# Attention's one rule for the order of work becomes three written orders, one for each engine

### What does this kernel compute?

```python
xn = _layernorm(x)
q_lat = rmsnorm(xn @ q_a_w, q_a_norm_w)                # rank 192
kv_lat, k_pe = split(xn @ kv_a_w)                      # 64 and 64
idx_scores = einsum('bqn,bnqk->bqk', iw, relu(einsum('bqnd,bkd->bnqk', iq, ik)))
mask = top_k(idx_scores where causal, 128) & causal
scores = (q_nope . k_nope + rope(q_pe) . rope(k_pe)) * 192 ** -0.5
attn = softmax(where(mask, scores, -inf))              # 32 heads, 1024 x 1024
s = (attn @ v).reshape(b, 1024, 32 * 128) @ o_w
g = silu(xn @ W_base.T + b_base + mixture of 8 low-rank experts)
out = x + s * g
```

### What was edited?

The list of one rule goes. Each engine has a written list of its own: TensorE's, ScalarE's and VectorE's. All items, their instructions and their semaphores stay; the ring's banks now follow TensorE's list. A turned piece, a value product or a normalization may now stand anywhere in its engine's list. ScalarE's copy of the late queries and its rounding to the high part become two items. Before the first output product TensorE gets a wait for the last late queries' copy.

```diff
-def attention_plan():
-    chunks = [[n for n, c in enumerate(CHUNKS) if c[0] == i] for i in range(TILES)]
-    fill_at = {}
-    for k, b in enumerate(LATE_BATCHES):
-        for at, what in ((0, "pe"), (2, "c"), (3, "ph")):
-            fill_at.setdefault(at + 4 * k, []).append((what, b))
-    for k, pair in enumerate(range(EARLY_PAIRS, NPAIR)):
-        fill_at.setdefault(5 + 3 * k, []).append(("vo", pair))
-    for g in range(NGRP):
-        work = [("ot", g)] + [("f", g, j) for j in range(GH // 2) if g < NGRP - 1]
-        for at, w in zip((0, 1, 3, 5, 7), work):
-            fill_at.setdefault(NQ * (g + 1) + 1 + at, []).append(w)
-    def scores(i):
-        masks = [("m", m) for m, piece in enumerate(MASK_PIECES) if piece[0] == ORDER[i]] if i < NQ else []
-        return [("s", i)] + masks
-    plan = [w for k in (0, 1) for i in (0, 1) for w in scores(i) if (w[0] == "m") == k] + fill_at.pop(0)
-    for i in range(TILES + 1):
-        fill = fill_at.pop(i, [])
-        if i < TILES:
-            plan += [("t", n) for n in chunks[i]]
-        plan += fill[:1]
-        if i + 2 < TILES:
-            plan += scores(i + 2)
-        if i:
-            plan += [("av", n) for n in chunks[i - 1]]
-        plan += fill[1:]
-    for at in sorted(fill_at):
-        plan += fill_at[at]
-    return plan
-PLAN = attention_plan()
-RING = ("m", "t", "ot", "vo")
-RING_USES = [w for w in PLAN if w[0] in RING]
+def items(table):
+    return [(kind, *map(int, number)) for kind, *number in (item.split(".") for item in table.split())]
+PE_ORDER = items("""
+    rope.2 score.0 mask.0 mask.1 mask.2 mask.3 score.1 mask.4 mask.5 turn.0 latent.2 mask.6 score.2 turn.1 turn.2
+    value.0 score.3 mask.7 rope.3 score.4 turn.3 value.1 mask.8 value.2 mask.9 score.5 turn.4 mask.10 turn.5 value.3
+    score.6 score.7 turn.6 value.4 mask.11 value.5 turn.7 latent.3 turn.8 score.8 turn.9 value.6 score.9 score.10
+    value.7 turn.10 value.8 turn.11 vo.14 value.9 score.11 turn.12 turn.13 value.10 value.11 turn.14 score.12 join.0
+    value.12 score.13 value.13 turn.15 value.14 turn.16 turn.17 score.14 value.15 score.15 turn.18 value.16 turn.19
+    value.17 out.0.0 score.16 turn.20 value.18 score.17 turn.21 vo.15 value.19 value.20 out.0.1 turn.22 score.18
+    turn.23 turn.24 value.21 score.19 turn.25 out.0.2 value.22 value.23 turn.26 score.20 out.0.3 turn.27 join.1
+    score.21 value.24 turn.28 turn.29 value.25 value.26 turn.30 out.1.0 score.22 value.27 out.1.1 value.28 value.29
+    score.23 turn.31 turn.32 score.24 value.30 score.25 turn.33 turn.34 value.31 turn.35 score.26 value.32 score.27
+    value.33 turn.36 score.28 turn.37 value.34 turn.38 value.35 out.1.2 value.36 join.2 turn.39 score.29 turn.40
+    value.37 value.38 turn.41 out.1.3 turn.42 value.39 score.30 value.40 value.41 turn.43 score.31 turn.44 value.42
+    out.2.0 turn.45 value.43 turn.46 turn.47 value.44 out.2.1 value.45 out.2.2 value.46 value.47 join.3 out.2.3
+""")
+ACT_ORDER = items("""
+    mask.0 mask.1 exp.0 mask.2 mask.3 mask.4 mask.5 exp.1 turn.0 mask.6 latent.2 turn.1 exp.2 rope.2 turn.2 mask.7
+    high.2 turn.3 exp.3 mask.8 mask.9 turn.4 exp.4 turn.5 mask.10 exp.5 turn.6 rope.3 mask.11 turn.7 exp.6 turn.8
+    latent.3 exp.7 turn.9 high.3 turn.10 exp.8 exp.9 turn.11 vo.14 turn.12 exp.10 turn.13 exp.11 turn.14 join.0
...
+    turn.23 exp.18 turn.24 turn.25 turn.26 exp.19 turn.27 join.1 exp.20 turn.28 turn.29 exp.21 turn.30 exp.22
+    turn.31 turn.32 exp.23 turn.33 turn.34 exp.24 turn.35 exp.25 turn.36 exp.26 turn.37 turn.38 exp.27 join.2
+    turn.39 turn.40 exp.28 turn.41 exp.29 turn.42 turn.43 exp.30 turn.44 exp.31 turn.45 turn.46 turn.47 join.3
+""")
+DVE_ORDER = items("""
+    masked.0 rope.2 masked.1 low.0 masked.2 low.1 masked.3 norm.0 low.2 masked.4 low.3 norm.1 rope.3 masked.5 low.4
+    norm.2 low.5 masked.6 low.6 norm.3 masked.7 low.7 norm.4 masked.8 low.8 low.9 masked.9 norm.5 low.10 masked.10
+    norm.6 low.11 masked.11 low.12 norm.7 low.13 masked.12 norm.8 low.14 masked.13 norm.9 low.15 low.16 norm.10
...
+    masked.25 low.33 norm.21 low.34 masked.26 low.35 norm.22 low.36 masked.27 norm.23 low.37 low.38 masked.28
+    norm.24 masked.29 low.39 norm.25 low.40 low.41 norm.26 masked.30 low.42 norm.27 low.43 masked.31 norm.28 low.44
+    low.45 norm.29 low.46 low.47 norm.30 norm.31
+""")
+RING = [w for w in PE_ORDER if w[0] in ("mask", "turn", "join", "vo")]
...
+        BANK = {w: TBANK[use % len(TBANK)] for use, w in enumerate(RING)}
...
-            def ring_free(use):
+            def ring_free(w):
+                use = RING.index(w)
                 if use < len(TBANK):
-                    return
-                w = RING_USES[use - len(TBANK)]
-                if w[0] == "m":
-                    pe.wait_ge(s_mrepc, w[1] + 1)
-                elif w[0] == "t":
-                    pe.wait_ge(s_lo, w[1] + 1)
-                elif w[0] == "ot":
-                    pe.wait_ge(s_ot, 4 * w[1] + 4)
+                    return BANK[w]
+                kind, n = RING[use - len(TBANK)]
+                if kind == "mask":
+                    pe.wait_ge(s_mrepc, n + 1)
+                elif kind == "turn":
+                    pe.wait_ge(s_lo, n + 1)
+                elif kind == "join":
+                    pe.wait_ge(s_ot, 4 * n + 4)
                 else:
-                    pe.wait_ge(s_voc, w[1] + 1)
-            use = 0
-            for w in PLAN:
-                if w[0] in RING:
-                    ring_free(use)
-                    bank = TBANK[use % len(TBANK)]
-                    use += 1
-                if w[0] == "m":
+                    pe.wait_ge(s_voc, n + 1)
+                return BANK[w]
+            for w in PE_ORDER:
```

### What did one profiled run look like?

How to read it: one execution, slowest core, us unless ns; L and a number is a source line. 1 busy time by engine, 2 the same in 40 slices (tenths; PEclk the granted TensorE clock), 3 DMA queues, 4 the chain that set the end, 5 groups by cost and what they waited for, 6 DMA issues and landing times.

```text
span 212.3 us, 4100 instructions; the slowest of 8 cores (206.2 to 212.3 us)
## 1 busy us (share of the span) xinstructions
PE 182.5 (86%) x1461; PEld 139.9 (66%) x1461; DVE 155.9 (73%) x365; ACT 130.7 (62%) x286; POOL 49.3 (23%) x54
## 2 busy tenths in 40 slices
PE   0277899999999999889777979988998999989874
PEld 0145459988899999523146867966786777767552
DVE  2685556249999999999966537668899687768643
ACT  2137522248891777898846797897575766666410
POOL 8000000000000814998913346280000000000000
PEclk9999999999999999999979999999999999999979
DMA  6996998979970299450940000000000000000001
GB/s 171 205 331 175 342 363 305 316 249 304 293 281 15 65 308 311 129 230 14 268 166 2 0 3 2 0 3 0 3 2 3 0 3 2 0 3 0 5 0 49
DMA packets 6964, 26.11 MB, mean 123 GB/s; under 512 B 1184, under 2 KB 1824, under 8 KB 5792
## 3 DMA queue, kind: packets, MB, share of 16 engines
q1 hardware_dynamic: 6944, 25.84, 38.1%
HBM read 25.58 MB, written 0.26 MB: 122 GB/s over the span
## 4 chain that ended last, share of the span: by engine, by line
PE 58%; ACT 16%; DMA 8%; issue 8%; DVE 7%; SPq 1%; ACTq 0%
PE ps L929 51%; PE ps L1170 6%; DMA wearly<-in_wown 5%; ACT treg L629 4%; DMA spare<-in_vow 4%; ACT treg L469 4%; DVE treg L895 2%; ACT pairw L469 2%; DVE Sm L870 2%; ACT Qh L469 2%; ACT treg L585 1%; DVE wearly L903 1%; DVE On L879 1%; ACT cf L469 1%; ACT xreg L469 1%
## 5 line engine op out<-in xcount | busy, mean ns | idle before, releaser
L469 ACT ACTIVATE treg<-ps 128x384 f16<-128x384 f32 (+4 forms) x56 | 26.1, 504 | 20.1 <-PE ps L1170 19.4
L870 DVE CUSTOM_DVE_ANT_0 Sm<-ps,xreg 128x128 f32<-128x128 f32 (+7 forms) x32 | 24.2, 755 | 14.0 <-ACT xreg L469 10.1
L895 DVE TENSOR_TENSOR treg<-ps,treg 128x384 f16<-128x384 f32 (+3 forms) x48 | 25.1, 551 | 8.5 <-ACT treg L469 8.4
L629 ACT ACTIVATE treg<-Sm,nmax 128x128 f32<-128x128 f32 (+7 forms) x32 | 24.8, 775 | 3.7 <-DVE nmax L870 3.5
L1170 PE MATMUL ps<-ident,treg 128*128 128x128 f32 x144 | 22.0, 280 | 3.6 <-ACT treg L629 3.2
L929 PE MATMUL ps<-KTh,Qh 128*128 128x512 f32 (+3 forms) x48 | 20.8, 434 | 0.2 <-ACT ireg L590 0.2
L929 PE MATMUL ps<-ireg,pairw 128*128 128x512 f32 (+1 forms) x40 | 18.0, 569 | 2.8 <-ACT pairw L469 1.8
L842 DVE MAX8 top<-acc 128x8 f32<-128x1024 f32 x16 | 19.6, 1226 | 0.5
L844 DVE MATCH_REPLACE8 acc<-top,acc 128x1024 f32<-128x1024 f32 x16 | 19.3, 1209 | 0.0
L929 PE MATMUL ps<-Vhl,treg 128*128 128x64 f16 x432 | 18.0, 193 | 0.9 <-DVE On L879 0.8
L929 PEld LDWEIGHTS ps<-Vhl,treg 128*128 128x128 f16 x432 | 14.8, 98 | 5.7 <-issue 2.7
(11 more groups left out here) (172 smaller groups left out, 361.9 us busy)
## 6 DMA issues: line engine op xcount, KB each, us to landing
ireg<-in_iqw SPq DMA_DIRECT2D x4, 1024.0 KB, 17.8
hreg<-in_headw SPq DMA_DIRECT2D x4, 1024.0 KB, 11.0
spare<-in_vow SPq DMA_DIRECT2D x6, 576.0 KB, 11.6
ireg<-in_vow SPq DMA_DIRECT2D x5, 576.0 KB, 13.1
xreg<-in_x SPq DMA_DIRECT2D x4, 512.0 KB, 9.4
pairw<-in_pairw SPq DMA_DIRECT2D x4, 512.0 KB, 11.0
hreg<-in_vow SPq DMA_DIRECT2D x3, 576.0 KB, 6.8
xreg<-in_vow SPq DMA_DIRECT2D x2, 576.0 KB, 6.7
```

The lines of the kernel that those rows point to most:

```text
L469: return nc.scalar.activation(out, in_, ACT.Copy)
L629: nc.scalar.activation(Pr[i % 2][:, 0:n], Sm2[i % 2][:, 0:n], ACT.Exp, bias=nmax[:, i:i + 1], scale=-1.0, accum_out=den[:, i:i + 1]).then_ ...
L870: V.tensor_tensor_reduce(Sm2[i % 2][:, 0:n], src, mrep[:, mask_at(b):mask_at(b) + n], -SCALE, 3.0e38, ALU.add, ALU.min, nmax[:, i:i + 1]). ...
L895: V.tensor_tensor(PTl[:, n % NBUF, 0:nb * P], ps[:, bank, 0:nb * P], PTh[:, n % NBUF, 0:nb * P], ALU.subtract).then_inc(s_lo, 1)
```

### How long did it take before?

| what | value |
|---|---|
| time, median of 3 runs (lowest, highest) | 213.1 us (211.57, 213.53) |
| the profiled execution: own time, span of its slowest core | 214.08 us, 212.3 us |
| spans of the eight cores | 206.2 to 212.3 us |
| TensorE busy, share of the span | 182.5 us, 86% |
| VectorE busy | 155.9 us, 73% |
| ScalarE busy | 130.7 us, 62% |
| TensorE busy in each 10 us from 110 to 200 us | 8.78, 8.70, 9.75, 8.95, 9.68, 8.83, 9.65, 8.85, 9.44 |
| the chain that ended last, share by engine | TensorE 58%, ScalarE 16%, DMA 8%, issue 8%, VectorE 7% |

### Faster or slower?

Run time went down by 2.7%.

| | before | after |
|---|---|---|
| time, median (lowest to highest) | 213.04 us (211.57 to 213.76) | 206.69 us (206.26 to 209.16) |
| ratio, 95% interval | | 0.9725 [0.9668, 0.9782] |
| spans of the eight cores in the profiled execution | 206.2 to 212.3 us | 200.6 to 207.4 us |
| from the start of the last early weight product to the last join, median of the eight cores | 93.99 us | 88.49 us |
| of that TensorE idle, median of the eight cores | 9.17 us | 5.48 us |

One run of the kernel after took 228.97 us, with the cores of one die at a granted clock of 0.82 to 0.90; such runs are left out of the ranges and ratios here and of the times in the experiments. The kernel became 2.75% faster, by the ratio 5.9 us. 209.2 us was forecast, with the time inside the range; the gain was 1.5 times the one forecast (5.9 against 3.9 us).

A forecast was written before the change was run, and what follows sets the result against it. TensorE was taken to bound attention, with only its idle time winnable: neutral start, some 2.5 us in the body, 1.5 us at joins and drain, about 4 us; 213.1 - 3.9 = 209.2 us, range 205.0 to 213.5.

The forecast's parts named there:

- What bounds it: Attention, about 110 to 203 us: TensorE bounds it, no work is added or removed, only engines' waiting time can change.
- The share that can be won: TensorE's gaps in attention, 7.4 us idle plus some 2 us drain: a little under half of 9.4 us, about 4 us.
- The drain: End of attention, some 2 us idle: an output product fills the gap behind the last join; 1.5 us with the joins.
- ScalarE's lead: ScalarE's 18.8 us of waiting for transposes in attention: costs nothing by itself, only says that ScalarE has room.
- The joins: TensorE's 1.8 us waits for ScalarE's copies of a joined group: later output products fill them; 1.5 us with the drain.
- A neutral start: Attention's dependent start, 107 to 115 us: nothing won overall, though rope product ahead makes first scores about 1 us later.
- The strongest way to the other side: TensorE's transposes wait for VectorE's late low halves, 0.1 us at half of 48 pieces; start 2 us later: 217.5 us.

### Why the direction was right and the size too small

- **What bounds it.** The prediction said that TensorE bounds attention, that no work goes, and that only its idle time can be won. In attention that held. The main cause of the 2.75% is that TensorE no longer runs dry: idle between the last early weight product and the last join fell from 9.2 to 5.5 us in the median core, 3.9 us of the 5.5 in one new stall, and from 140 to 190 us it is 0.00 us on all eight cores, where it was 3.9 to 4.2 us. That whole interval became 5.5 us shorter (94.0 to 88.5 us): 3.7 us is idle time, about 1 us an output product that now stands behind the last join, and what the rest is stays open.
- **The share that can be won: the step that was mis-sized.** The prediction took a little under half of 9.4 us of gaps: nothing at the start, 2.5 us in the body, 1.5 us at the joins and in the drain (4.0 us together; its sum takes off 3.9). The body and its joins gave back all of their gaps, 7.6 us in the median core (9.2 us less the 1.6 us that are left beside the new stall: 0.9 us ahead of attention and 0.7 us at the last join); the prediction had no row for "half". Against that stands the new stall near the start, 3.9 us, where the prediction had put nothing. That the two come to 3.7 us, near the forecast, is luck. What the gain has beyond the forecast came mostly at the very end, under "The drain".
- **ScalarE's lead.** The prediction read ScalarE's 18.8 us of waiting as room only. It is room, but the place of its items decided more than the whole gain: with the exponentials alone put back to their old place, the new kernel took 227 us, TensorE waiting 15.3 us for them; with the exponentials alone moved ahead in the old kernel it took 228.2 us, ScalarE waiting 38.6 us for maskings. VectorE's list counts as well: with it derived from TensorE's the new kernel took 219.5 and 221.8 us, in part by a longer stall at the start. So ScalarE's and VectorE's lists are both needed beside TensorE's; that the gain lies in scores, maskings and exponentials running further ahead together fits these runs, and TensorE's list with the old order on both other engines was not run.
- **The joins.** The prediction counted TensorE's 1.8 us of waits for a joined group's copies as waits that a later output product fills. They went, but not as a part that stands by itself: with the output products alone later in the old kernel, these waits went too, and the time rose by 1.4%, because value products then waited 6.3 us for normalizations.
- **A neutral start: wrong.** The new lists filled small gaps at the start and made a new stall there: VectorE stood 4.3 us at a rotation that waited for GpSimd, and TensorE 3.9 us for VectorE. With that rotation later the stall shrank to 1.9 us and the time to 205.0 us. The strongest way to the other side, as the prediction saw it, was TensorE waiting for an item that VectorE reaches late; the stall is just that, at another item, and it was outweighed.
- **The drain.** The prediction expected about 1.5 us at the joins and in the drain. The output product kept for the pause behind the last join is worth some 0.7 us (with it put back to its old place the interval up to the last join was that much longer on cores at the full clock). Beside it came what was not foreseen: the last product took 3.73 us on all cores, at a granted clock of 1.00, where five of eight had needed 5.3 to 5.4 us at a low clock (0.69 on the slowest). On the slowest core of each profile that is 1.7 us; if other executions are like these two, it is most of the 2.0 us that the gain has above the forecast, which had no term for it. Why the clock fell there is open: it did so only in kernels with a pause of TensorE right ahead of that product, on 8 of 32 profiled cores, and on none of 32 where an output product fills the pause; but with the pause put back into the new kernel seven of eight cores kept the full clock, so the pause alone is not enough.

VectorE and ScalarE work strictly in the order of their lists: in the new kernel's stall the masking that TensorE needed was ready at 122.0 us (core 2) and started at 126.49, behind the rotation; in the old kernel with the exponentials moved ahead ScalarE copied a piece that was ready at 152.60 us (core 7) only at 154.25, behind an exponential that waited. The Trainium skill ("TensorE: Matmul & The Clock Gate", section "Architectural detail: the array is 16× 32×32, not 1× 128×128") says that both are strictly first in, first out, while TensorE's queue can pull weight loads ahead of matmuls; the 4.33 us at the rotation agree with what it says of VectorE.

### What carries over to other kernels?

When several in-order engines pass tiles to each other, read the gaps of the bounding engine as the most that a better order can win there, and don't halve them without a reason: here a consistent set of orders won 7.6 of 9.2 us. But judge it as a set: two single parts of it, put into the old lists, cost 1.4 and 6.6%, and with one engine's list put back the new kernel was 3.6 or 6.7% slower than the old one. A filler's worth is the wait that it hides where it stands now: before moving one, look at what its old place will expose. After a reordering, look for the one long new wait; here it was a third engine's buffer, and moving one item off it gave 1.7 us more.

### What was not expected of the hardware?

After TensorE's stall the granted clock fell, so that the price went on when the stall was over. Core 0 of the new kernel (start:end, length, TensorE busy, clock):

```profile
124.00:128.00 4.00, 4.00 (x51) 1.00 0.01 4
128.00:132.00 4.00, 0.53 (x3) 0.85 0.00 0
132.00:136.00 4.00, 3.55 (x25) 0.50 0.01 2
136.00:140.00 4.00, 4.00 (x38) 0.79 0.02 4
140.00:144.00 4.00, 4.00 (x48) 1.00 0.00 0
```

TensorE was busy 0.53 of the 4 us from 128 to 132; from 132 to 136 the clock was 0.50, the lower of the two levels (1.2 GHz), and it was back at 1.00 from 140 on. The size isn't the same on all cores: on core 2, whose stall ended at 127.5 us, 128 to 132 us showed 0.59 and 132 to 136 us already 0.98. The kernel before, with short gaps all over its body, shows 1.00 from 120 to 200 us on the same view of its slowest core.
